# A decoder layer on one core: every TensorE product of 512 columns written as two of 256

**Trace summary.** One profiled execution on the slowest core, in us unless ns is written; L12 is line 12 of the kernel. 1 busy time (PEld: TensorE's weight loads), 2 busy tenths in 40 slices (PEclk: granted clock), 3 DMA queues, 4 the chain that ended last, 5 costly groups with the idle time before them and its releaser, 6 DMA issues. The chain is left out here.

```text
span 1942.2 us, 39318 instructions
## 1 busy us (share of the span) xinstructions
PE 1879.4 (97%) x11084; PEld 1689.9 (87%) x11085; DVE 1019.8 (53%) x2203; ACT 858.9 (44%) x1880; POOL 1026.2 (53%) x1095
## 2 busy tenths in 40 slices
PE   5999999999999999999989999899999999999998
PEld 4888888888888888888878899789899999999997
DVE  4654444444566666666667555444444544444444
ACT  4554454444565666756655312223233333333332
POOL 5544444442345445454665206786733324588887
PEclk8999999999999999999989999899999999999999
DMA  8776677666867868777545328877744444699999
GB/s 317 237 249 233 224 229 229 234 227 237 298 216 271 305 233 308 258 264 279 190 130 164 98 99 277 246 242 226 225 130 133 130 132 133 163 221 220 203 221 270
DMA packets 235905, 422.49 MB, mean 218 GB/s; under 512 B 41232, under 2 KB 98320, under 8 KB 235792
## 3 DMA queue, kind: packets, MB, share of 16 engines
q1 hardware_dynamic: 119408, 310.79, 48.5%
q10 hardware_dynamic: 95904, 59.15, 11.0%
q0 software_dynamic: 20480, 51.13, 10.4%
HBM read 276.13 MB, written 144.83 MB: 217 GB/s over the span
## 5 line engine op out<-in xcount | busy, mean ns | idle before, releaser
L1139 PE MATMUL bank<-w_hi,xT 128*128 x1776 | 476.9, 331 | 3.8 <-DVE xT L1760 3.8
L1000 PE MATMUL bank<-w_hi,xT 128*128 128x512 f32 x1024 | 357.7, 410 | 6.9 <-DMA xT<-xT_att 5.4
L1139 PEld LDWEIGHTS bank<-w_hi,xT 128*128 128x128 f32 x1776 | 316.7, 189 | 11.6 <-issue 7.0
L1405 POOL TENSOR_TENSOR rr<-rr,expo 128x4 f32<-128x4 f32 x128 | 129.0, 1007 | 343.5 <-DVE rr L1656 343.2
L1139 PE MATMUL bank<-w_lo,xT 128*128 x888 | 287.2, 323 | 0.0
L1000 PEld LDWEIGHTS bank<-w_hi,xT 128*128 128x128 f32 x1024 | 195.2, 191 | 51.3 <-issue 8.3
L1149 PE MATMUL bank<-w_hi,hT 128*128 x666 | 230.7, 401 | 8.0 <-DVE hT L614 8.0
L1760 DVE TENSOR_TENSOR xT<-bank,xT 128x512 fp32r<-128x512 f32 x111 | 76.7, 691 | 269.8 <-ACT xT L1320 254.0
L1024 PE MATMUL bank<-w_hi,xT 128*128 128x256 f32 x1024 | 208.7, 289 | 0.0
L1000 PE MATMUL bank<-w_lo,xT 128*128 128x512 f32 x512 | 204.4, 399 | 0.0
L1047 PE MATMUL bank<-w_hi,oT 128*128 128x512 f32 x512 | 192.6, 417 | 0.0
(11 more groups left out here) (245 smaller groups left out, 4055.9 us busy)
## 6 DMA issues: line engine op xcount, KB each, us to landing
xT<-xT_att SPq DMA_DIRECT2D x126, 512.0 KB, 4.8
w_hi<-w_split SPq DMA_DIRECT2D x64, 512.0 KB, 6.2
w_lo<-w_split SPq DMA_DIRECT2D x64, 512.0 KB, 7.1
rows_flat<-blank SPq DMA_DIRECT2D x111, 264.0 KB, 5.2
raw<-in_weights SPq DMA_DIRECT2D x82, 276.0 KB, 3.2
w_split<-w_hi SPq DMA_DIRECT2D x64, 276.0 KB, 3.5
w_split<-w_lo SPq DMA_DIRECT2D x64, 276.0 KB, 3.8
xT<-xT_ffn SPq DMA_DIRECT2D x32, 512.0 KB, 3.7
```

The lines of the kernel that those rows point to most:

```text
L1000: last = pe.matmul(bank[par][:, :], xT[:, par, a, c * P:(c + 1) * P], w_hl[w][:, fw, c * 512:(c + 1) * 512], start=n == 0, stop=n == 11)
L1139: last = pe.matmul(out_[:, 0:I], xT[:, par, a, c * P:(c + 1) * P], flat(w_hl[w])[:, bass.ds(at + (c * CW + half_ * (I + E)), I)], start=n ...
L1405: pool.tensor_tensor(rr[:, :], rr[:, :], expo[:, :], ALU.pow).then_inc(pw_done, 1)
```

**Timings so far.**

| | before |
|---|---|
| time, median of 3 (lowest to highest) | 1943.69 us (1942.42 to 1944.13) |
| profiled execution, its own time | 1943.97 us |
| profiled execution, span | 1942.2 us |
| granted TensorE clock, mean | 0.989 of full |
| PE busy | 1879.4 us (97%), 11084 matmuls |
| PEld busy (weight loads) | 1689.9 us (87%), 11085 loads |
| DVE, ACT, POOL busy | 53%, 44%, 53% |
| DMA | 217 GB/s over the span |

**Task.**

```python
def attn(x):                     # x: (16, 128, 512), layer-normed
    q, k, v = (heads(x @ w.T) for w in (wq, wk, wv))
    q, k = rope(rmsnorm(q)), rope(rmsnorm(k))
    s = 50 * tanh(q @ k.T * 128 ** -0.5 / 50)
    return softmax(causal(s)) @ v -> merged heads @ wo.T
x = x + attn(layernorm(x))
x = x + wkv(w, u, k=layernorm(x), v=ctx_2048)
h = layernorm(x)
combine = top6(softmax(h @ gate_w.T))
gate, up = split(h @ w1[e].T)    # 352 + 352 columns, per expert
x = x + sum_e combine[e] * ((silu(gate) * up) @ w2[e].T) + shared(h)
```

**Modification.** At each of the four places an outer loop over the two halves of the output is put around the accumulation. The stationary tile is thus named, and loaded, once for each half. The waits ahead of the group and the signal at its end stay where they were.

```diff
@@ -590,13 +590,14 @@
             last.then_inc(done, 1)
 
         def second(pe, bw, out):
-            n = 0
-            for c in range(IC):
-                for a, w in TERMS:
-                    at = W2_AT + c * D
-                    last = pe.matmul(out[:, :], hT[:, a, c * P:(c + 1) * P], w_hl[w][:, bw, at:at + D],
-                                     start=n == 0, stop=n == 3 * IC - 1)
-                    n += 1
+            for m in range(2):
+                n = 0
+                for c in range(IC):
+                    for a, w in TERMS:
+                        at = W2_AT + c * D + m * 256
+                        last = pe.matmul(out[:, m * 256:(m + 1) * 256], hT[:, a, c * P:(c + 1) * P],
+                                         w_hl[w][:, bw, at:at + 256], start=n == 0, stop=n == 3 * IC - 1)
+                        n += 1
             last.then_inc(yF_done, 1)
 
         def hidden_transposes(pe, out):
@@ -994,13 +995,15 @@
                         else:
                             pe.wait_ge(xT_in[par], 8 * (s - par))
 
-                        n = 0
-                        for c in range(KC):
-                            for a, w in TERMS:
-                                last = pe.matmul(bank[par][:, :], xT[:, par, a, c * P:(c + 1) * P],
-                                                 w_hl[w][:, fw, c * 512:(c + 1) * 512],
-                                                 start=n == 0, stop=n == 11)
-                                n += 1
+                        for h in range(2):
+                            n = 0
+                            for c in range(KC):
+                                for a, w in TERMS:
+                                    at = c * 512 + h * 256
+                                    last = pe.matmul(bank[par][:, h * 256:(h + 1) * 256],
+                                                     xT[:, par, a, c * P:(c + 1) * P],
+                                                     w_hl[w][:, fw, at:at + 256], start=n == 0, stop=n == 11)
+                                    n += 1
                         last.then_inc(qk_done, 1)
                     if isinstance(s, int) and s == 1:
                         pe.wait_ge(hiA, READY)
@@ -1040,13 +1043,14 @@
                         pe.wait_ge(oT_lo, s - 2)
                         wait(pe, acc_done, s - 3)
                         bw = behind(s, fw, b, 3)[0]
-                        n = 0
-                        for h in range(HG):
-                            for a, w in TERMS:
-                                at = QK_COLS + V_COLS + h * D
-                                last = pe.matmul(Y_[:, :], oT[:, a, h, :], w_hl[w][:, bw, at:at + D],
-                                                 start=n == 0, stop=n == 5)
-                                n += 1
+                        for m in range(2):
+                            n = 0
+                            for h in range(HG):
+                                for a, w in TERMS:
+                                    at = QK_COLS + V_COLS + h * D + m * 256
+                                    last = pe.matmul(Y_[:, m * 256:(m + 1) * 256], oT[:, a, h, :],
+                                                     w_hl[w][:, bw, at:at + 256], start=n == 0, stop=n == 5)
+                                    n += 1
                         last.then_inc(wo_done, 1)
                     if mid:
                         pe.wait_ge(qkT_out, s)
@@ -1143,13 +1147,14 @@
                     last.then_inc(done, 1)
 
                 def second_at(at, out_):
-                    n = 0
-                    for c in range(IC):
-                        for a, w in TERMS:
-                            last = pe.matmul(out_[:, :], hT[:, a, c * P:(c + 1) * P],
-                                             flat(w_hl[w])[:, bass.ds(at + (W2_AT + c * D), D)],
-                                             start=n == 0, stop=n == 3 * IC - 1)
-                            n += 1
+                    for m in range(2):
+                        n = 0
+                        for c in range(IC):
+                            for a, w in TERMS:
+                                last = pe.matmul(out_[:, m * 256:(m + 1) * 256], hT[:, a, c * P:(c + 1) * P],
+                                                 flat(w_hl[w])[:, bass.ds(at + (W2_AT + c * D + m * 256), 256)],
+                                                 start=n == 0, stop=n == 3 * IC - 1)
+                                n += 1
                     last.then_inc(yF_done, 1)
 
                 def block_step(i, par, front, nxt, load, back, last_at=None):
```

**Predicted.** The prediction took TensorE to bound the kernel; 3591 x (2 x 0.117 - 0.233) gave about 0 us, with a small lean to slower for the extra instructions. It forecast 1946 us, between 1934 and 1985.

**After the run.** Change in run time: +1.1%.

The changed kernel took 1966.54 us (median of 4 runs, 1962.49 to 1969.48) against 1943.91 us (median of 4) for the kernel before in the same comparison: a ratio of 1.0109, 95% interval 1.0093 to 1.0125, so about 21 us or 1.1% slower. The profiled execution has a span of 1960.6 us, 18.4 us more than before, at a mean granted clock of 0.991 of full (0.989 before); the clock has no part in it.

The account below looks back on a forecast made before the run.

Parts of the forecast that it names:

- TensorE bounds the kernel where the change acts: Attention and routed experts' loop: TensorE busy 496.22 of 500.00 and 644.04 of 650.00 us, so product cost reaches the end.
- two halves cost what a whole product did: At all changed products: two of 256 columns at 0.117 us each cost 0.233 us, like one of 512; extra weight loads hidden.
- about 0 us: Whole kernel: 3591 x (2 x 0.117 - 0.233), about 0 us; rounding of starts could hide 11 us in all.
- more instructions in the same time would lean it to slower: TensorE must be fed more instructions in the same time: a little lean to slower, with no separate size given.
- average of 142 ns per product: Routed experts' loop: 177 ns per product becomes 142 ns with nine more per block of 36.
- the strongest way to the other side: Routed experts' loop: address arithmetic and issue hold 18 halves per block to 150 ns, not 117; adds 66 us, about 2010 us.
- within 0.2%: Whole kernel: time stays within 0.2% of the kernel before; chance 0.45.
- slower: Whole kernel: slower than the kernel before by over 0.2%; chance 0.43.

Follow-up runs that it names:

- the same, ten address instructions: Against the kernel with halves only in the loop's second block: the first three of its 18 half products multiply a fixed tile; 1956.36 us, ratio 1.0059.
- the same, none: Against the kernel with halves only in the loop's second block: all 18 half products of its down projection multiply a fixed tile; 1945.09 us, ratio 1.0000.

**Why the prediction was right or wrong.**

```profile
L1149 PEldq FUSED_REGOPS  x3: 46/46/46, 1500.2 to 1500.7; - x3
...
L1178 PEldq COMPARE_BRANCH  x1: 215/215/215, 1501.0 to 1501.0; - x1
...
L1158 PEldq TENSOR_LOAD <-dE x1: 298/298/298, 1501.5 to 1501.5; - x1
...
L1139 PEldq FUSED_REGOPS  x3: 42/46/46, 1502.3 to 1502.8; - x3
```

```profile
L1154 PEldq FUSED_REGOPS  x6: 46/46/46, 1501.6 to 1502.8; - x6
...
L1183 PEldq COMPARE_BRANCH  x1: 215/215/215, 1503.1 to 1503.1; - x1
...
L1163 PEldq TENSOR_LOAD <-dE x1: 298/298/298, 1503.5 to 1503.5; - x1
...
L1143 PEldq FUSED_REGOPS  x2: 42/44/46, 1504.4 to 1504.6; - x2
```

The gate's first product stands at 1502.85 us in the first of these turns, well behind its address instruction, and at 1504.46 in the second, right behind it. Over all 54 turns, in us from the first product of the down projection ahead of the branch (medians):

| kernel | first address instruction | end of the address instructions | gate's first address instruction | gate's first product |
|---|---|---|---|---|
| before | -0.50 | 0.22 | 1.57 | 2.10 |
| changed | -0.50 | 0.95 | 2.29 | 2.39 |
| halves in the second block only | -0.50 | 0.94 | 2.29 | 2.39 |
| the same, ten address instructions | -0.48 | 0.76 | 2.10 | 2.19 |
| the same, none | | 0.02 | 1.39 | 2.15 |

Three readings add up to the loss. The stream starts only 0.50 us ahead, because it stands at the wait for the hidden tile, which it passes 0.04 us after VectorE has written the tile's low part. Each address instruction takes 0.12 us of it (0.72 us for six, 1.45 us for twelve), and from their end over the branch and the load to the next address instruction it takes 1.36 to 1.37 us (median) in every kernel of the table. A product that is late starts 0.10 us behind its address instruction. So the halves allow the next product at -0.50 + 1.45 + 1.36 + 0.10 = 2.41 us, and it came at 2.39, while the halves' own work is over at 2.14: that is the 0.25 us of idle time, and 0.09 us of an unhidden weight load come behind it. In the kernel before the same sum is 1.68 us, under the 2.10 us of its nine products. Behind the first block, without a branch, the gate's first address instruction of the changed kernel comes at 1.91 us, in time.

The gap went away when instructions of these PEldq rows were taken out on either side of the branch: 2.15 us from the first product of the down projection to the gate's without the address instructions ahead of it, 2.14 us without the load and the address instructions behind it, against 2.39. Two things stay open: what part of the 1.36 us the branch and the load have by themselves (they last 0.22 and 0.30 us in the median, and the load up to 1.0 us in the changed kernel), and why halves in the first block alone cost 7.1 us in the loop, more than the 2.4 us that the first blocks of the changed kernel pay (there the gate's address instruction came 0.14 us ahead of its product in the median, in the changed kernel 0.23 us).

- That TensorE bounds the kernel where the change acts: right. It was busy 644.04 of 650.00 us in the loop, and the time that its own products lost there went to the end.
- That two halves cost what a whole product did, 2 x 0.117 against 0.233 us: right. Attention's queries and keys took 2.838 us a group instead of 2.884, the down projections 2.14 instead of 2.10 where no branch follows. With halves everywhere but in the loop the kernel took 1937.69 us, 0.9968 of before: outside the loop the change even gains about 6 us, and 128 groups of queries and keys at 0.046 us make 5.9 of them. The sum of "about 0 us" had no gain in it, and why these halves come cheaper stays open.
- That more instructions in the same time would lean it to slower: right in direction, and this is the term that was mis-sized. The forecast lay 2 us above the kernel before, and the loop lost 24.0 us. Its average of 142 ns per product looked comfortable and hid the stretch that matters: 18 halves at 119 ns each, with address instructions among them, and the branch and the load behind them. Time to spare elsewhere in the turn doesn't help this stretch, since the stream starts it only 0.50 us ahead, at the wait for the hidden tile.
- That the strongest way to the other side would be halves held to 150 ns by address arithmetic, 2010 us: the culprit was named, its form was wrong. Twelve address instructions take 1.45 us for 18 halves, 80 ns each, so they never held them back. The halves kept 119 ns throughout, and the loss came after them, at one point of each turn, 0.39 us instead of 18 x 0.033 = 0.6 us in every block.
- The forecast: 1946 us, with 1934 to 1985 as range and "within 0.2%" slightly ahead of "slower". The time of 1966.54 us lies in the range, and the less likely of the two near-equal cases came. The sum had no term for the loss that occurred: the range holds it because it was drawn wide for another form of it, and that is in part luck.

**What to carry to other kernels.**

Where TensorE is full, as here (97%), splitting its products into halves cost next to nothing (2.14 us instead of 2.10 for a down projection) where its instruction stream was ahead of it, and unrolled code was ahead of it even at 0.113 us a product. In a loop, count the instructions of the last group before the branch back (loads, products, address arithmetic, the branch, register loads behind it) against the time of that group's work and the lead that the stream has where it begins, not against the average of the turn. The stream's lead was lost here at the wait for the hidden tile: the sequencer passed it 0.04 us after the tile was written, and the first address instruction behind it came only 0.50 us ahead of its product. Put long products and few address instructions right before the branch, and load the next turn's registers late or behind work that needs none. A wait for "issue" in the view of waits whose count is near the loop's number of turns is the sign of it, and the source view of a register instruction's line then gives its durations and starts.

**What the runs showed of the hardware that had not been expected.**

- Weight loads of 128 x 128 with each 256-column product stay hidden: PEld was busy 625.61 of 650.00 us in the loop, and the halves still ran at 0.119 us.
- The place of the same instructions in a turn decided their price: nine more products and six more address instructions cost 7.1 us in the loop's first block and 18.5 us in its second.
- The branch back was free where the stream was ahead (0.12 us from the last half to the next product, with no load of an address behind it). With the load it was hidden too in the kernel before, whose address instruction came 0.53 us ahead of its product.
- An instruction that works out an address from a register lasts 32 or 46 ns in the trace, but takes 0.12 us of TensorE's stream. The compare and branch lasts 0.22 us (median; 0.08 to 0.24), the load of a register 0.30 us (median; 0.30 to 1.12 in the kernel before).
- In attention twelve products of 512 columns cost 0.046 us more than their 24 halves, at the same granted clock (1.00 in both traces between 300 and 700 us). What causes it stays open.
